# Projection stage of a fused attention and FFN block: another order of its matmul groups, and the layernorm one tile behind

## What was changed

The projection starts with eight groups, halves of tiles 0, 1 and 2 and then the rest of tile 0 (it was all twelve groups of tiles 0 to 2). Then it goes tile by tile, so that slots 1 and 2 have only two groups each and the FFN begins in slot 8 (it was slot 6). The layernorm of tile `j` starts in slot `j + 1` as before, but the slot's own matmuls are now of tile `j + 1` (it was tile `j + 3`). Transposes are in slot `j + 3` throughout, after the first group, and VectorE's copy of them is ahead of its second evacuation. The buffer `abuf` holds three tiles in place of four; `ymid` and `junk` have places of their own, so that waits around them go. TensorE no longer waits for the copies of V's ends ahead of the attention stage but at the first `values`; GpSimd waits for them instead.

```diff
--- before.py
+++ after.py
@@ -37,7 +37,7 @@
 LAG_S = 3
 LAG_T = LAG_S + 3
 QUERIES = 2 * KWIN
-LEAD = 3
+LEAD = 1
 FFN0 = 1 + NT - LEAD
 SLOTS = FFN0 + NT
 NBANK = 6
@@ -131,10 +131,10 @@
     maskb = place("maskb", SW, BF16, at_f + 67456)
     lnw = place("lnw", D, BF16, at_f + 8192)
     lnb = place("lnb", D, BF16, at_f + 12288)
-    ymid = place("ymid", D, F32, at_f)
-    junk = place("junk", D, BF16, at_wp + 57344)
+    ymid = place("ymid", D, F32, at_f + 49152)
+    junk = place("junk", D, BF16, at_f + 65536)
     xre = place("xre", D, F32, at_f + 16384)
-    abuf = place("abuf", 4 * D, F32, at_f + 24576)
+    abuf = place("abuf", 3 * D, F32, at_f + 24576)
     xnb = place("xnb", 2 * D, BF16, at_f + 57344)
     gam = place("gam", D, F32, at_wp)
     bet = place("bet", D, F32, at_wp + 8192)
@@ -312,8 +312,8 @@
 
 
 
-    lead = [("p", t_, ng) for ng in range(4) for t_ in range(LEAD)]
-    rest = [("p", t_, ng) for t_ in range(LEAD, NT) for ng in range(4)]
+    lead = [("p", t_, ng) for t_, ng in ((0, 0), (0, 1), (1, 0), (1, 1), (2, 0), (2, 1), (0, 2), (0, 3))]
+    rest = [("p", t_, ng) for t_ in range(LEAD, NT) for ng in range(4) if ("p", t_, ng) not in lead]
     ffn = [("f", t_, ng) for t_ in range(NT) for ng in range(4)]
     order = lead + rest + ffn
     gidx = {g: i for i, g in enumerate(order)}
@@ -364,7 +364,7 @@
         return tst[:, t_ * 16 + i:t_ * 16 + i + n]
 
     def at(t_):
-        return abuf[:, (t_ % 4) * D:(t_ % 4 + 1) * D]
+        return abuf[:, (t_ % 3) * D:(t_ % 3 + 1) * D]
 
     def xb(t_):
         return xnb[:, (t_ % 2) * D:(t_ % 2 + 1) * D]
@@ -394,8 +394,7 @@
 
     def turned(s):
 
-        j = s - 2 if s < FFN0 else s - 3
-        return j if job(j) and s != FFN0 else None
+        return s - 3 if job(s - 3) else None
 
     with nc.Block() as blk:
 
@@ -484,6 +483,7 @@
                         g_.tensor_copy(v_end(ng, vt - 1, h2), VTOK4[0:16, 4 * ng:4 * ng + 4, vt, 64 * h2:64 * h2 + 64]
                                        ).then_inc(vt_made, 1)
             g_.wait_ge(mask_in[1], 16)
+            g_.wait_ge(vt_made, 56)
             for G in range(STEPS + LAG_T):
                 g, r_ = G - LAG_S, G - LAG_S - 2
                 if step(G) and G % 4 in (1, 2) and 1 <= G // 4 < 15:
@@ -624,7 +624,9 @@
             def values(g):
                 ph = g // 4
                 t.wait_ge(p_ev, g + 1)
-                if g:
+                if g == 0:
+                    t.wait_ge(vt_made, 56)
+                else:
                     t.wait_ge(o_evv, g)
                     t.wait_ge(o_evs, g)
                 for i in range(2):
@@ -642,7 +644,7 @@
                         t.wait_ge(o_evv, 4 * max(kc + 1, 14))
                         t.wait_ge(o_evs, 4 * max(kc + 1, 14))
                     if kc == 0:
-                        if stage == "p" and t_ == 0:
+                        if stage == "p" and t_ < 3:
                             t.wait_ge(wp_in[ng], 16)
                         if i >= NBANK:
                             t.wait_ge(evacd, i - NBANK + 1)
@@ -673,7 +675,6 @@
                 v_tile(n, 8, 16)
 
             t.wait_ge(padded, 4)
-            t.wait_ge(vt_made, 56)
             for G in range(STEPS + LAG_T):
                 g, h = G - LAG_S, G - LAG_T
 
@@ -700,7 +701,7 @@
 
             for i in range(4):
                 tail_mm(i, 14, 16)
-            for i in range(4, 4 * LEAD):
+            for i in range(4, len(lead)):
                 tail_mm(i, 0, 16)
             for s_ in range(1, SLOTS):
                 stage, t_ = ("p", s_ - 1 + LEAD) if s_ < FFN0 else ("f", s_ - FFN0)
@@ -710,9 +711,10 @@
                     t.wait_ge(tev_v, t_ + 1)
                     t.wait_ge(tev_s, t_ + 1)
                 for ng in range(4):
-                    tail_mm(gidx[(stage, t_, ng)], 0, 16)
+                    if gidx[(stage, t_, ng)] >= len(lead):
+                        tail_mm(gidx[(stage, t_, ng)], 0, 16)
                     j = turned(s_)
-                    if ng == (2 if s_ < FFN0 else 0) and j is not None:
+                    if ng == 0 and j is not None:
                         t.wait_ge(xn_made, j + 1)
                         for half in range(2):
                             if j:
@@ -803,22 +805,14 @@
                 if att_strip(G) is not None:
                     sign(att_strip(G))
 
-            def squares(s_, j):
-
-                return xb(j) if s_ < FFN0 else junk[:]
-
             for s_ in range(1, SLOTS + 1):
                 todo = list(tail_strips(s_))
                 j, u = s_ - 1, s_ - FFN0 - 1
                 if job(j):
                     s.wait_ge(evacd, gidx[("p", j, 3)] + 1)
-                    if s_ < FFN0 and j >= 2:
-                        s.wait_ge(half_tr, 2 * (j - 2) + 2)
-                    elif s_ == FFN0:
-                        s.wait_ge(bank_mm, 4 * NT)
-                    elif s_ > FFN0:
+                    if j:
                         s.wait_ge(y_sq, j)
-                    s.activation(squares(s_, j), at(j), AF.Square, accum_out=sc(j, 4)).then_inc(a_sq, 1)
+                    s.activation(junk[:], at(j), AF.Square, accum_out=sc(j, 4)).then_inc(a_sq, 1)
                 for i in todo:
                     sign(i)
                 if 0 <= u < NT - 1:
@@ -858,7 +852,7 @@
                     s.wait_ge(a_sq, j + 1)
                     if job(u):
                         s.wait_ge(f_sq, u + 1)
-                    s.activation(squares(s_, j), at(j), AF.Square, accum_out=sc(j, 10)).then_inc(y_sq, 1)
+                    s.activation(junk[:], at(j), AF.Square, accum_out=sc(j, 10)).then_inc(y_sq, 1)
                     rstd(sc(j, 12), sc(j, 12), j + 1, y_var, eps2, 1.0 + EPS).then_inc(y_rstd, 1)
         @blk.vector
         def _(v):
@@ -994,9 +988,8 @@
                 v.tensor_scalar(var, squares, 1.0 / D, total_, ALU.mult, ALU.subtract).then_inc(var_sem, 1)
 
             v.wait_ge(projb_in, 16)
-            for ng in range(4):
-                for t_ in range(LEAD):
-                    evac(t_, ng)
+            for stage, t_, ng in lead:
+                evac(t_, ng)
             v.wait_ge(lnp_in[0], 16)
             v.wait_ge(lnp_in[1], 16)
             for s_ in range(1, SLOTS + 1):
@@ -1004,9 +997,10 @@
 
                 def take(ng):
                     if s_ < FFN0:
-                        if ng == 0 and job(c):
-                            v.wait_ge(y_out, 16 * (c + 1))
-                        evac(s_ - 1 + LEAD, ng)
+                        if ng == 0 and s_ >= 3:
+                            v.wait_ge(y_out, 16 * (s_ - 2))
+                        if ("p", s_, ng) not in lead:
+                            evac(s_, ng)
                     elif s_ < SLOTS:
                         evac_ffn(u, ng)
                     if u == NT - 1:
@@ -1019,19 +1013,11 @@
                     v.reduce_max(colmax[:], amaxc[:, 0:32], axis=AX.X).then_inc(col_max, 1)
                 if job(c):
                     v.wait_ge(y_sq, c + 1)
-                    if c == 0:
-                        mid = at(c)
-                        v.wait_ge(y_out, 16)
-                    else:
-                        mid = ymid[:]
-                        if c == 1:
-                            v.wait_ge(signed, 32)
-                            v.wait_ge(amaxed, 32)
-                    then(v.scalar_tensor_tensor(mid, at(c), sc(c, 11), lnw[:], ALU.subtract, ALU.mult))
+                    then(v.scalar_tensor_tensor(ymid[:], at(c), sc(c, 11), lnw[:], ALU.subtract, ALU.mult))
                     v.wait_ge(y_rstd, c + 1)
                     if c >= 2:
                         v.wait_ge(half_tr, 2 * (c - 2) + 2)
-                    v.scalar_tensor_tensor(xb(c), mid, sc(c, 12), lnb[:], ALU.mult, ALU.add).then_inc(xn_made, 1)
+                    v.scalar_tensor_tensor(xb(c), ymid[:], sc(c, 12), lnb[:], ALU.mult, ALU.add).then_inc(xn_made, 1)
                 if s_ == FFN0:
                     v.wait_ge(max_in, 16)
                     v.wait_ge(gb_in[0], 16)
@@ -1073,12 +1059,12 @@
                     v.wait_ge(f_rstd, p + 1)
                     then(v.tensor_mul(sc(p, 15), sc(p, 15), sc(p, 14)))
                     v.tensor_scalar(sc(p, 15), sc(p, 15), sc(p, 8), -1.0, ALU.add, ALU.mult).then_inc(f_bias, 1)
-                take(1)
-                take(2)
                 if turned(s_) is not None:
                     v.wait_ge(half_tr, 2 * turned(s_) + 1)
                     dst, src = halfT(turned(s_), 0)
                     v.tensor_copy(dst, src).then_inc(tev_v, 1)
+                take(1)
+                take(2)
                 if job(j):
                     v.wait_ge(y_made, j + 1)
                     stats_of(sc(j, 9), sc(j, 10), sc(j, 11), sc(j, 12), y_sq, j + 1, y_var)
```

## What the kernel has to compute

```python
def _layernorm(x):                      # over the last axis, eps 1e-5
    return (x - mean(x)) / sqrt(var(x) + eps)

# attention with a window of 8 keys to either side, 32 heads of 64; x is (1, 8192, 2048)
def attn(x, qkv_w, proj_w, proj_b):
    q, k, v = split(x @ qkv_w.T)
    a = softmax(where(m != 0, (q @ k.T) * 64 ** -0.5 * m, -inf))
    return (a @ v) @ proj_w.T + proj_b

def ffn(x, weight, gamma, beta, ln_weight, ln_bias):
    xn = _layernorm(x) * ln_weight + ln_bias
    return (xn @ sign(weight).T) * max(abs(weight)) * gamma + beta

x = x + _layernorm(attn(_layernorm(x), ...))
x = x + _layernorm(ffn(_layernorm(x), ...))
```

## The kernel as it stood

| | |
|---|---|
| median of three runs | 693.56 us |
| the profiled execution | 693.35 us |
| its span, slowest core | 691.8 us |
| TensorE matmul busy | 633.5 us (92%) |
| VectorE busy | 429.9 us (62%) |
| ScalarE busy | 338.4 us (49%) |
| GpSimd busy | 236.1 us (34%) |
| chain that ended last, TensorE's share | 76% |
| chain that ended last, VectorE's share | 8% |
| the same, `issue` | 8% |

### One profiled run, no edit

The page is one execution under the profiler, slowest core; times in us unless marked ns, Lnnn a source line. Parts: engine busy times, 40 slices in busy tenths (PEclk is TensorE's granted clock), DMA queues, the critical chain, the costliest instruction groups (busy, mean ns, idle before and its releaser), DMA issues.

```text
span 691.8 us, 13015 instructions; the slowest of 8 cores (688.5 to 691.8 us)
## 1 busy us (share of the span) xinstructions
PE 633.5 (92%) x3736; PEld 340.4 (49%) x3792; DVE 429.9 (62%) x805; ACT 338.4 (49%) x1018; POOL 236.1 (34%) x391
## 2 busy tenths in 40 slices
PE   0599999998999999999999998999999998898993
PEld 0344444445566666666666665444454444343441
DVE  6797301112667777777777777323698758877665
ACT  0222110101678888888888888602444415444333
POOL 2012232121767766666667777400001000000000
PEclk9999999999999999999999999999999999999997
DMA  8994959930336666656666663970634595653553
GB/s 195 279 245 118 187 86 158 172 65 1 62 64 124 127 128 130 124 126 125 126 125 124 125 122 77 166 186 18 195 122 153 177 294 152 200 181 123 164 200 122
DMA packets 18101, 98.06 MB, mean 142 GB/s; under 512 B 2274, under 2 KB 2274, under 8 KB 11490
## 3 DMA queue, kind: packets, MB, share of 16 engines
q0 software_dynamic: 10656, 67.11, 44.0%
q1 hardware_dynamic: 7378, 30.12, 16.7%
HBM read 114.00 MB, written 16.78 MB: 189 GB/s over the span
## 4 chain that ended last, share of the span: by engine, by line
PE 76%; issue 8%; DVE 8%; ACT 3%; DMA 3%; POOL 1%; DVEq 0%; ACTq 0%; SPq 0%; POOLq 0%
PE bank L596 32%; PE bank L658 22%; PE bank L557 13%; DVE bnst L872 3%; PE bank L612 2%; PE bank L620 2%; PE bank L631 2%; DMA bet<-bias_bc 2%; DMA xhalo<-x_shard 1%; DVE ymid L1030 1%; ACT junk L861 1%; DVE fbuf L986 1%; PE bank L722 1%; PE bank L573 1%; PE bank L621 0%
## 5 line engine op out<-in xcount | busy, mean ns | idle before, releaser
L596 PE MATMUL bank<-lnT,wbf 128*128 128x347 bf16 (+2 forms) x1249 | 244.5, 337 | 3.6 <-POOL Vt L484 2.0
L596 PEld LDWEIGHTS bank<-lnT,wbf 128*128 128x128 bf16 x1280 | 122.8, 98 | 85.8 <-issue 2.5
L798 ACT ACTIVATE tstrip<-tstrip,soft 128x144 f32<-128x144 f32 x256 | 102.9, 403 | 37.8 <-DVE soft L966 36.8
L456 POOL TENSOR_TENSOR tstrip<-tstrip,maskb 128x288 f32<-128x288 f32 x128 | 93.5, 731 | 78.3 <-DVE tstrip L904 78.1
L557 PE MATMUL bank<-vwbf,lnT 128*128 128x512 bf16 x499 | 113.1, 383 | 6.0 <-ACT lnT L731 5.2
L658 PE MATMUL bank<-Wp,attnT 128*128 128x512 bf16 x500 | 113.7, 382 | 1.2 <-DVE attnT L961 0.6
L658 PE MATMUL bank<-Wf,attnT 128*128 128x512 fp8e4 x512 | 114.1, 385 | 0.0
L904 DVE TENSOR_TENSOR tstrip<-bank,maskm 128x288 f32<-128x288 f32 x128 | 58.2, 454 | 51.4 <-PE bank L612 50.9
L557 PEld LDWEIGHTS bank<-vwbf,lnT 128*128 128x128 bf16 x512 | 49.5, 98 | 66.4 <-issue 10.3
L658 PEld LDWEIGHTS bank<-Wf,attnT 128*128 128x128 bf16 x512 | 50.8, 100 | 61.4 <-issue 3.7
L658 PEld LDWEIGHTS bank<-Wp,attnT 128*128 128x128 bf16 x512 | 50.0, 99 | 59.0 <-issue 2.6
(11 more groups left out here) (109 smaller groups left out, 713.0 us busy)
## 6 DMA issues: line engine op xcount, KB each, us to landing
fwstage<-ffn_wt SPq DMA_DIRECT2D x32, 512.0 KB, 6.1
wbf<-qk_strips POOLq DMA_DIRECT2D x32, 512.0 KB, 5.8
xbuf<-x_shard POOLq DMA_DIRECT2D x8, 1024.0 KB, 13.9
Wp<-proj_wt POOLq DMA_DIRECT2D x4, 2048.0 KB, 32.0
xre<-x_shard POOLq DMA_DIRECT2D x8, 1024.0 KB, 8.4
y_scratch<-abuf POOLq DMA_DIRECT2D x8, 1024.0 KB, 5.7
ybuf<-y_scratch SPq DMA_DIRECT2D x8, 1024.0 KB, 8.4
out<-fbuf POOLq DMA_DIRECT2D x7, 1024.0 KB, 10.4
```

The source lines that it names most:

```text
L456: g_.tensor_add(ts3(g)[:, 2 * i:2 * i + 2, :], ts3(g)[:, 2 * i:2 * i + 2, :], window(maskb, g, i)).then_inc(biased, 1)
L596: last = t.matmul(qkbanks[gg % 3][:, 0:wd], wslot(2 * ph + is_k)[:, kc * 128:(kc + 1) * 128], lnT[:, kc * TOK + c0:kc * TOK + c0 + wd], st ...
L798: last = s.activation(ts3(m)[:, u, :], ts3(m)[:, u, :], AF.Exp, bias=neg_max(m)[:, u:u + 1], accum_out=total(m)[:, u:u + 1])
```

## Forecast, written ahead of the run

The prediction took TensorE to bound the projection and VectorE the FFN's first slots. Its terms, -12 - 2 + 9 + 2 = -3 us, gave 690.5 us, with a range of 684.5 to 696.5 us.

## Measured

Run time went down by 0.93%.

The kernel after takes 0.9907 of the time before, with a 95% interval of 0.9884 to 0.9931, so it is 0.9% faster: 686.64 and 687.14 us against a median of 693.29 us in the same session. Two further runs of it, of 712.5 and 713.0 us, had the cores of one die at a clock of 0.95 and are left out of the comparison.

A forecast was written before the change was run, and what follows sets the result against it.

The forecast's parts named there:

- 12 us lost in the FFN's slots: From 551 us to near 626 us, TensorE's waits and clock together lose 12 us; nearly all was to come back.
- V's ends: TensorE's wait of 2.0 us for V's ends was to go, as `values` comes six steps later.
- the cost in the projection: At the projection's start, TensorE waits 5 us for `xb` of tile 0, then 4 us more; clock costs 2 us.
- The way to the slower side: Projection weight's last quarter, read at 460 us, 7 us earlier: TensorE might wait up to 6.5 us more, giving 697 us.

## Afterwards

### Why the prediction was right, and what it mis-sized

The prediction was 690.5 us (684.5 to 696.5 us) and faster; the kernel took 686.6 and 687.1 us. The direction, the place and nearly every term held; the sum was short by some 4 us. By the medians of the cores, the projection cost 8.6 us where 11 us were forecast, the FFN gave back 13.2 us where 12 were forecast, and the projection began 2.6 us earlier where 2 were forecast. The larger part is thus the cost, which was put too high. The first two figures are without 0.9 us, the transposes of one tile that moved from the FFN to the projection, which cancel in the sum.

- **The main cause.** The kernel is faster chiefly because VectorE's layernorm of the last tiles moved out of the FFN's slots. Before, the slots that held the layernorm of one tile, the residual sum of the next and the output of a third took 20.5 us, TensorE waited 9.5 us in them and ran at a granted clock of 0.88 to 0.92. After, the FFN stage takes 113.0 us in place of 127.1 us, with at most 0.2 us of wait at its transposes and a clock of 1.00. VectorE had 16.2 to 16.3 us of passes in such a slot of 20.5 us before, and in the first two it stood 3.0 us more for ScalarE's sum of squares of a tile's second layernorm, so what moved out lay on both engines. With three VectorE passes of 2.35 us left out of these slots in the old kernel and nothing else changed, the kernel took 685.65 us (0.9884 of the time before), and the waits fell to 4.3 us. With the FFN begun one slot later, its stage took 119.5 us (median of the cores), half of the way. The new places of the buffers and of the transposes were not tried alone.
- **The first term that was mis-sized: 12 us lost in the FFN's slots.** The stage got shorter by 14.1 us, 13.2 us of it lost time and 0.9 us the moved transposes. The count of work against time stopped at the last wait, near 626 us, and left out what the clock cost behind it. In the kernel before, TensorE's clock was granted at half in three stretches on the slowest core, each at the end of a wait or right behind it, and the third lies after the count:

```profile
585.70:589.10 3.40, 2.88 (x19) 2.06 (x20) 0.32 (x4) 3.29 (x4) 0.00 (x0) 0.50 1.03 255
606.20:609.60 3.40, 2.85 (x19) 2.06 (x20) 0.35 (x3) 3.33 (x4) 0.00 (x0) 0.50 0.64 263
626.70:630.10 3.40, 3.40 (x10) 1.20 (x9) 3.29 (x5) 0.00 (x0) 0.53 (x1) 0.50 0.03 5
```

  In the last one a matmul of 512 columns started every 427 ns, and every 216 ns where the clock was 1.00; half of the 3.4 us, 1.7 us, was lost there (an estimate from this row).
- **V's ends: 2 us forecast.** The wait is gone and did not come back as another. The projection begins 2.6 us earlier (median of the cores); alone, this part of the change gave a ratio of 0.9975, that is 1.7 us.
- **The second term that was mis-sized, the cost in the projection: waits of 5 and 4 us and 2 us of clock forecast.** The waits were 5.0 and 2.3 us on the slowest core (3.0 to 5.6 and 0.8 to 3.6 us by core), and the clock there was 0.89 over 31 us. The stage grew by 9.5 us (median of the cores), of which 0.9 us are the moved transposes, so 8.6 us against 11. The mechanism was named only in part: VectorE was seen as late by its passes and a wait of about 5 us for a weight strip, which was 4.6 us. With VectorE freed of these strips the first wait stayed at 2.6 to 5.4 us (3.0 to 5.6 with them), since ScalarE took the sign of the same strip ahead of tile 0's root and stood 5.3 us for its load. Only with the strips moved away from both engines did the first wait go on all cores; the second stayed at 1.1 to 2.4 us on four of them, and the stage fell from 132.5 to 125.0 us.
- **The way to the slower side: the last quarter of the weight read 7 us earlier, up to 6.5 us.** It was near: TensorE waited 0.5 us for it on two of the eight cores. On a third it waited 0.9 us at the same group. The profile puts this down to an evacuation of VectorE, but of a bank that the group does not use, and that quarter landed there at 458.5 us, 0.3 us before TensorE went on. The other five did not wait. With a lead of two whole tiles, where that quarter is needed one group earlier still, the wait was 0.3 to 4.0 us by core and took most of the gain on the slowest (691.75 us).
- **A rival that fell.** The waits before were put down to VectorE's copy of the transposed half, and the change moves that copy ahead. Alone, it did nothing (693.33 us, ratio 1.0001): ScalarE's half then came last.

On the clock, a matmul of 512 columns lasts 379 ns in the long stretches and up to 634 ns behind the waits; the clock of the three stretches above was 0.50, and a window's 0.89 is a mean of 1.00 and 0.50. The Trainium skill (TensorE: Matmul & The Clock Gate, Part 1: The HAM clock gate) says that the clock has two levels, 1.2 and 2.4 GHz. The trace agrees in their ratio.

On VectorE's passes, the trace has 2,293 ns for the fp32 addition over 2,048 columns (mean of three in the FFN's first slots), and 2,346 to 2,352 ns for the layernorm's passes. The Trainium skill (VectorE: DVE Perf Modes, the section on the TRN2 errata) gives 2,291 ns for the addition, and the trace agrees.

### What to carry to other kernels

Where two stages meet, count the passes of the helping engine slot by slot, not over the stage: leftover work that fits beside one stage's matmuls can make the next stage's slots over a third longer (20.5 us for 14.9), and the clock lost behind the waits adds to them: on the slowest core three stretches of 3.4 us at half clock, about 5 us (an estimate: half of 10.2 us), beside 9.5 us of waits. When such work is moved earlier, look at what stands ahead of its first item on every engine in its chain; a wait of 5.3 us for a load, in front of a 0.3 us root, cost more than two passes of 2.35 us. An instruction that a wait is put down to is the last of several, and moving it alone may only show the next: with VectorE's copy moved ahead, the waits were 9.3 us where they had been 9.5, half of them now put down to ScalarE's copy.

### What the runs showed that was not expected

- With the abs-max of the last weight strips left out, VectorE's 4.6 us wait for a strip went, but TensorE's first wait stayed: the time came back as 8.5 us for ScalarE's root, because both engines stood for the same load.
- One late load can make one core the slowest. With the last strips moved to later slots, the same 1 MB load of `xre` took 8.7 to 11.1 us on seven cores and 18.9 us on the eighth in the same execution; that core's FFN took 120.4 us against 113.1 on the quickest, and spans went from 674.1 to 684.7 us, where the kernel before has 688.5 to 691.8.
- The granted clock fell behind small waits. With one VectorE pass left out for each of three tiles, single waits of at most 2.2 us were left, and the window from 598 to 616 us on the slowest core still had a granted clock of 0.91.
